# Head projections from products of two-part operands, with ScalarE and VectorE making the parts

**Profile.** One profiled execution on the slowest core, in us unless ns is written; L12 is line 12 of the kernel. 1 busy time (PEld: TensorE's weight loads), 2 busy tenths in 40 slices (PEclk: granted clock), 3 DMA queues, 4 the chain that ended last, 5 costly groups with the idle time before them and its releaser, 6 DMA issues. The chain is left out here.

```text
span 3998.4 us, 74993 instructions
## 1 busy us (share of the span) xinstructions
PE 3688.1 (92%) x30244; PEld 2586.1 (65%) x30244; DVE 2501.5 (63%) x2873; ACT 2061.4 (52%) x3649; POOL 1773.0 (44%) x876
## 2 busy tenths in 40 slices
PE   8999699999999998769996699999998759999998
PEld 6777466666666664469985355555554448888886
DVE  4444778788887884666654777777773553433442
ACT  3222366666666664156662366666665144444442
POOL 0000387778778776011110588888886011111110
PEclk9999799999999999879998799999999879999999
DMA  7666724442442432546653523323211423343341
GB/s 234 228 230 227 178 69 104 104 103 74 106 109 74 106 74 90 182 136 218 209 168 129 146 75 79 80 76 78 77 39 66 165 98 113 112 118 118 108 115 38
DMA packets 289886, 485.19 MB, mean 121 GB/s; under 512 B 23104, under 2 KB 121920, under 8 KB 287552
## 3 DMA queue, kind: packets, MB, share of 16 engines
q1 hardware_dynamic: 273312, 440.39, 37.0%
q0 software_dynamic: 14752, 40.38, 4.3%
q10 hardware_dynamic: 1536, 0.40, 0.1%
HBM read 350.67 MB, written 130.02 MB: 120 GB/s over the span
## 5 line engine op out<-in xcount | busy, mean ns | idle before, releaser
L897 ACT ACTIVATE attn_probs<-attn_low 128x512 f32<-128x512 f32 (+1 forms) x2368 | 1234.3, 595 | 462.7 <-PE attn_low L808 347.2
L938 DVE TENSOR_REDUCE attn_parts<-attn_mx 128x4 f32<-128x2048 f32 x538 | 1232.6, 2291 | 361.5 <-PE attn_mx L780 359.5
L759 POOL TENSOR_TENSOR attn_psums<-attn_psums,attn_probs 128x1024 f32<-128x1024 f32 x536 | 1275.7, 2380 | 65.7 <-ACT attn_probs L897 0.4
L808 PE MATMUL attn_low<-attn_queries,attn_keys 97*128 97x256 f32 (+1 forms) x4736 | 913.3, 310 | 11.7 <-DMA attn_queries<-attn_topT 5.8
L808 PEld LDWEIGHTS attn_low<-attn_queries,attn_keys 97*128 97x128 f32 x4736 | 656.8, 189 | 369.3 <-ACT attn_probs L897 186.7
L825 PE MATMUL attn_low<-attn_probs,attn_values 128*32 128x256 f32 x9472 | 628.5, 383 | 1.4 <-ACT attn_probs L897 1.4
L1622 DVE TENSOR_TENSOR ring_low<-ring_raw,ring_high 128x2048 fp32r<-128x2048 f32 x128 | 293.1, 2292 | 206.9 <-ACT ring_high L1579 206.9
L756 POOL TENSOR_TENSOR attn_psums<-attn_probs 128x1024 f32<-128x1024 f32 x88 | 209.8, 2385 | 366.0 <-ACT attn_probs L897 366.0
L825 PEld LDWEIGHTS attn_low<-attn_probs,attn_values 128*32 128x32 f32 x9472 | 247.4, 109 | 182.4 <-ACT attn_probs L897 1.8
L1536 PE MATMUL ffn_up<-ffn_xH,ring_high 128*128 128x256 f32 (+1 forms) x1024 | 347.7, 340 | 2.7 <-DVE ffn_xL L1628 2.7
L1536 PE MATMUL ffn_up<-ffn_xH,ring_low 128*128 128x256 f32 (+1 forms) x1024 | 348.1, 340 | 0.0
(11 more groups left out here) (180 smaller groups left out, 4425.1 us busy)
## 6 DMA issues: line engine op xcount, KB each, us to landing
ring_raw<-in_L_ffn_W_dram SPq DMA_DIRECT2D x128, 1024.0 KB, 5.4
attn_keys<-l_cross_keys SPq DMA_DIRECT2D x96, 512.0 KB, 6.8
attn_queries<-l_queries SPq DMA_DIRECT2D x48, 512.0 KB, 4.8
l_cross_keys<-proj_high SPq DMA_DIRECT2D x64, 256.0 KB, 2.5
l_cross_keys<-proj_lowp SPq DMA_DIRECT2D x64, 256.0 KB, 3.0
l_cross_values<-proj_vout SPq DMA_DIRECT2D x64, 256.0 KB, 3.1
attn_keysn<-l_cross_keys SPq DMA_DIRECT2D x16, 1024.0 KB, 5.0
attn_values<-l_cross_values SPq DMA_DIRECT2D x32, 512.0 KB, 8.2
```

Source lines behind the costliest of these rows:

```text
L759: pool.tensor_tensor(ps, ps, at, ALU.add).then_inc(added, 1)
L808: mm = pe.matmul(out[:, n0:], KS[b][0:3 * HD + 1, h, kb * P:(kb + 1) * P], QS[b][0:3 * HD + 1, h, job.qb * QB + n0:(job.qb + 1) * QB], sta ...
L897: act.activation(probs[:, m % RING, i // 2, heads, n0:], sc[:, item % SC, :].rearrange("p (h q) -> p h q", q=QB)[:, :, n0:], ACT.Exp, scal ...
L938: op = dve.tensor_reduce(into, seen, AX.X, ALU.max)
```

**Starting point.**

| what | before |
|---|---|
| median of 3 runs | 4007.39 us |
| profiled execution's own time | 4000.16 us |
| its span | 3998.4 us |
| TensorE, VectorE, ScalarE, GpSimd busy in the span | 92%, 63%, 52%, 44% |
| output stage of block 0, stretch 1584 to 1668 us: TensorE, VectorE, ScalarE busy | 80.75, 52.84, 12.57 us |
| output stage of block 1, stretch 3085 to 3170 us: TensorE, VectorE, ScalarE busy | 79.86, 46.02, 12.57 us |
| GpSimd busy in both stretches | 0.00 us |
| granted TensorE clock in 1600 to 1650 and in 3100 to 3150 us | 1.00 |

**Task.**

```python
y = y_self + y_cross          # block 0; block 1 has one attention, so one y
x = x + jnp.tanh(g) * (y @ Wp + bp)
xn = _layernorm(x, axis=-1)
scores = xn @ Ws + bs         # 8 experts; the softmax and top-k follow
...
```

**Patch.** The weight and the attention output are each split into a high part (a copy to the type fp32r) and a low part (the f32 value less its high part, in fp32r). A chunk's product is then three fp32r products, high by high, low by high and high by low, in place of one f32 product. ScalarE makes the high parts and VectorE the low ones. The weight is loaded in four pieces and split piece by piece in the first tile's lead. The next block is added at the first tile of a block, not at the second; its high part is made at the second tile and its low part at the third. The loads of blocks 2 and 3 are issued three tiles earlier. GpSimd gets no work. Left out below are the semaphores' names.

```diff
     part_of = [next(u for u, (n0, n) in enumerate(PARTS) if n0 <= t * P < n0 + n) for t in range(TILES)]
     with Phase(nc, name) as ph:
         wo = ph.sb("wo", [P, C, D])
+        woH, woL = (ph.sb(f"wo{part}", [P, C, D], F32R) for part in "HL")
+        yH, yL = ([ph.sb(f"y{part}{n}", [P, C, BLK], F32R) for n in range(2)] for part in "HL")
         bo = ph.sb("bo", [P, D])
         wr = ph.sb("wr", [P, C, E])
         br = ph.sb("br", [P, E])
...
         bank = [ph.ps(f"bank{n}") for n in range(4)]
         turn = [ph.ps(f"turn{n}", (P, C, P)) for n in range(2)]
         lg = ph.ps("lg", (P, TILES, E))
...
+        wo_in = [ph.sem(f"wo_in{ch}") for ch in range(C)]
         y_in = [ph.sem(f"y_in{u}") for u in range(len(PARTS))]
         res_in = [ph.sem(f"res_in{i}") for i in range(BLOCKS)]
         x_stored = [ph.sem(f"x_stored{s}") for s in range(SLOTS)]
...

             n0, n = PARTS[u]
             return tile[n0 // BLK % 2][:, :, n0 % BLK:n0 % BLK + n]
+
+        FIRST = part_of[TB]

         with nc.Block() as block:
             @block.sync
...
                                  ).then_inc(res_in[i], DMA)

                 load_y(0)
-                sp.dma_start(wo[:, :, :], w_out.rearrange("(c p) n -> p c n", p=P)).then_inc(wo_in, DMA)
+                for ch in range(C):
+                    sp.dma_start(wo[:, ch, :], w_out[ch * P:(ch + 1) * P, :]).then_inc(wo_in[ch], DMA)
                 load_y(1)
                 sp.dma_start(bo[:, :], b_out.partition_broadcast(P)).then_inc(bo_in, DMA)
                 load_res(0)
...
                     if t < TILES:
                         if t % TB == 0 and t // TB + 1 >= 2 and t // TB + 1 < BLOCKS:
                             i = t // TB + 1
-                            if both:
-                                sp.wait_ge(y_sum, part_of[(i - 2) * TB + TB - 1] + 1)
-                            else:
-                                sp.wait_ge(product, (i - 1) * TB)
-                            load_y(part_of[i * TB])
                             sp.wait_ge(summed, (i - 1) * TB)
                             load_res(i)
+                        if t % TB == 1 and t // TB + 2 < BLOCKS:
+                            sp.wait_ge(y_low, part_of[t // TB * TB + TB - 1] + 1)
+                            load_y(part_of[(t // TB + 2) * TB])
                         sp.wait_ge(summed, t + 1)
                         sp.dma_start(dst[t * P:(t + 1) * P, :], xnew[t % SLOTS][:, :]).then_inc(x_stored[t % SLOTS], DMA)
                     if t:
...
             @block.tensor
             def _(pe):
                 def products(t):
-                    if t == 0:
-                        pe.wait_ge(wo_in, DMA)
-                    if both:
-                        pe.wait_ge(y_sum, part_of[t] + 1)
-                    else:
-                        pe.wait_ge(y_in[part_of[t]], DMA)
+                    pe.wait_ge(y_low, part_of[t] + 1)
                     if t >= 4:
                         pe.wait_ge(bank_read, t - 3)
                     n0 = t % TB * P
                     for ch in range(C):
-                        mm = pe.matmul(bank[t % 4][:, :], yt[t // TB % 2][:, ch, n0:n0 + P], wo[:, ch, :],
-                                       start=ch == 0, stop=ch == C - 1)
+                        if t == 0:
+                            pe.wait_ge(wo_low, ch + 1)
+                        for n, (y, w) in enumerate(((yH, woH), (yL, woH), (yH, woL))):
+                            mm = pe.matmul(bank[t % 4][:, :], y[t // TB % 2][:, ch, n0:n0 + P], w[:, ch, :],
+                                           start=ch == 0 and n == 0, stop=ch == C - 1 and n == 2)
                     mm.then_inc(product, 1)

                 def turns(t):
...

             @block.scalar
             def _(act):
+                def split_high(u):
+                    if both:
+                        act.wait_ge(y_sum, u + 1)
+                    else:
+                        act.wait_ge(y_in[u], DMA)
+                    if PARTS[u][0] >= 2 * BLK:
+                        act.wait_ge(product, PARTS[u][0] // P - TB)
+                    act.activation(cut(yH, u), cut(yt, u), ACT.Copy).then_inc(y_high, 1)
+
+                split_high(0)
+                for ch in range(C):
+                    act.wait_ge(wo_in[ch], DMA)
+                    act.activation(woH[:, ch, :], wo[:, ch, :], ACT.Copy).then_inc(wo_high, 1)
+                for u in range(1, FIRST):
+                    split_high(u)
                 for t in range(TILES + 2):
+                    if t % TB == 1 and t < TILES - TB:
+                        split_high(part_of[(t // TB + 1) * TB])
                     if t < TILES:
                         act.wait_ge(var_ready, t + 1)
                         if t >= 2:
...
                 def add_heads(u):
                     dve.wait_ge(y_in[u], 2 * DMA)
                     if PARTS[u][0] >= 2 * BLK:
-                        dve.wait_ge(product, PARTS[u][0] // P - TB)
+                        dve.wait_ge(y_low, part_of[PARTS[u][0] // P - TB - 1] + 1)
                     dve.tensor_tensor(cut(yt, u), cut(yin[0], u), cut(yin[1], u), ALU.add).then_inc(y_sum, 1)
+
+                def split_low(u):
+                    dve.wait_ge(y_high, u + 1)
+                    dve.tensor_tensor(cut(yL, u), cut(yt, u), cut(yH, u).bitcast(F32), ALU.subtract).then_inc(y_low, 1)

                 def begin(t):
                     dve.wait_ge(product, t + 1)
...
                 if b_router is None:
                     dve.memset(br[:, :], 0.0).then_inc(cleared, 1)
                     dve.wait_ge(cleared, 1)
-                if both:
-                    for u in range(part_of[TB]):
+                for u in range(FIRST):
+                    if both:
                         add_heads(u)
+                    split_low(u)
+                    for ch in range(C) if u == 0 else ():
+                        dve.wait_ge(wo_high, ch + 1)
+                        dve.tensor_tensor(woL[:, ch, :], wo[:, ch, :], woH[:, ch, :].bitcast(F32), ALU.subtract
+                                          ).then_inc(wo_low, 1)
                 for t in range(TILES + 1):
                     if t:
                         invert(t - 1)
...
                     if t < TILES:
                         residual(t)
                         moments(t)
-                        if both and t % TB == 1 and t < TILES - TB:
+                        if both and t % TB == 0 and t < TILES - TB:
                             add_heads(part_of[(t // TB + 1) * TB])
+                        if t % TB == 2 and t < TILES - TB:
+                            split_low(part_of[(t // TB + 1) * TB])
                 dve.wait_ge(routed, TILES)
                 dve.wait_ge(wr_in, DMA * (1 if b_router is None else 2))
                 dve.tensor_tensor(logits[:, :, :], lg[:, :, :], br[:, :].unsqueeze(1).to_broadcast([P, TILES, E]), ALU.add
```

More of the change, by code:

```diff
@@ L1000, in out_stage @@
         lg = ph.ps("lg", (P, TILES, E))
-        (wo_in, bo_in, wr_in, y_sum, product, bank_read, summed, stats_ready, var_ready, std_ready, rstd_ready, xn_ready,
+        (wo_high, wo_low, y_high, y_low, bo_in, wr_in, y_sum, product, bank_read, summed, stats_ready, var_ready, std_ready, rstd_ready, xn_ready,
          turned, xT_ready, routed, copied, cleared) = (
-            ph.sem(x) for x in ("wo_in", "bo_in", "wr_in", "y_sum", "product", "bank_read", "summed", "stats_ready",
+            ph.sem(x) for x in ("wo_high", "wo_low", "y_high", "y_low", "bo_in", "wr_in", "y_sum", "product", "bank_read", "summed", "stats_ready",
                                 "var_ready", "std_ready", "rstd_ready", "xn_ready", "turned", "xT_ready", "routed",
                                 "copied", "cleared"))
+        wo_in = [ph.sem(f"wo_in{ch}") for ch in range(C)]
         y_in = [ph.sem(f"y_in{u}") for u in range(len(PARTS))]
```

**After the run.** The kernel needs nearly the same time, 0.4% less.

The changed kernel takes 3993.43 us (median of 14 runs, 3987.58 to 4003.13) against 4008.48 us for the kernel before on the same chips (14 runs). The ratio is 0.996 with a 95% interval of 0.9953 to 0.9967, so 13 to 19 us are gained.

What follows compares the result with a forecast made beforehand. TensorE was taken to set the pace of both output stages at 4.77 us a tile. Gains of 7 us in the second stage and 3 us in the first sum to 10 us: 3997 us, range 3987 to 4006.

Steps and rivals of the forecast that it cites:

- the products on TensorE: Both output stages: twelve fp32r products replace four f32 ones, taking 0.71 us off TensorE's 4.77 us tile, to 4.06.
- The second stage: Second output stage: VectorE at 3.85 us a tile stays under TensorE's 4.06; 11 us over sixteen tiles, counted as 7.
- VectorE's 2.26 us of low part per block: Second output stage: the low part makes VectorE's tile 3.28 + 2.26/4 = 3.85 us, under TensorE's 4.06.
- the wait for the late low part: Second output stage: the next block's first product waits for it; with the first tiles, it cuts 11 us to 7.
- The first stage: First output stage: about 7 us from its blocks, less 3 for the early sum and 1 for the lead: 3 gained.
- the price of VectorE's pieces: First output stage: 4 x 3.28 + 2 x 2.26 = 17.6 us a block, making VectorE the limit in three blocks.
- The lead: Attention to first tile, first output stage: splitting the weight there costs perhaps another 1 us.
- From tile 12 to the logits: Last block of the first output stage: a gain of 2.9 us.
- The early sum: First output stage: the first in-loop sum, moved a tile earlier, holds VectorE 3 us until its data land.
- Slower?: Whole kernel: longer leads and an early sum holding VectorE over 3 us give about 4016 us; chance of slower 0.08.
- The feared lengthening of both leads: Both output stages: four weight pieces and splits on two engines lengthen the leads by several us, in the slower case.

**Why the prediction was right, and where it was off.**

**Main cause: the products on TensorE.** The prediction held that TensorE set the pace of both output stages at 4.77 us a tile, and that twelve fp32r products at 0.234 us would take 0.71 us off each tile. That held from the fifth tile on. Where TensorE still sets the pace after, a tile takes 4.10 us (forecast 4.06). Proof by undoing it alone: with all splits, loads and waits of the change kept and one f32 product per chunk put back, VectorE waits 1.49 us in its plain tiles again, the stages take 100.83 and 97.35 us, and the kernel takes 4010.05 us, ratio to before 0.9999. In the two stages' lengths (193.60 us before, 198.18 with the f32 product, 180.02 after) putting the short products in gives 18.2 us, and the splits and the new order take 4.6 of them back. Net 13.6 us; the timed kernels differ by 15, where 10 were forecast. Most of what the two stages gained beyond the forecast lies in the first.

**The second stage.** Forecast 7 us shorter, measured 7.70. The step that VectorE's 2.26 us of low part per block would stay under TensorE's time held: when two of the three products were left out, its third block fell from 16.58 to 14.48 us. That the sum came out so near is in part luck. The forecast took 11 us for sixteen tiles and some 4 off, for the first tiles and for a wait for the late low part. The first four tiles did gain less (1.30 us), but the wait for the late low part was 0.24 us, once. The stretch from tile 15 to the logits took 0.93 us more than before, at a granted clock of 0.74 against 0.83; in the first stage the same stretch took 1.06 us less, at 0.84 against 0.74. The two nearly cancel.

**The first stage: one step wrong.** Forecast 3 us shorter, measured 5.88. The prediction said that VectorE, with a sum and a low part in each of three blocks, would become the limit there: four tiles of 3.28 us plus two pieces of 2.26, 17.6 us a block, a gain of 1.5. It did not in the two middle blocks. They took 16.67 and 16.56 us, as long as the same blocks of the second stage (16.67 and 16.58), where VectorE has one piece less; TensorE was busy for all but 0.08 us of them, its tiles starting 4.07 to 4.28 us apart as in the last block (4.10), and they gained 4.9 us together in place of 3. What failed is the price of VectorE's pieces. A tile's 3.28 us hold 0.36 us in which VectorE waits for ScalarE's square root. Where a sum or a low part of 2.26 us stands between variance and reciprocal, the root is done meanwhile: after the sum at 1617.23 the reciprocal follows at 1619.42 without a wait, and the next plain tile shows its 0.36 us again at 1622.58. A tile with such a piece takes 4.93 us from bias to bias (1614.56 to 1619.49), not 5.54: 0.36 for the hidden root, the rest since each row starts a little before the last one ends. A plain tile takes 3.17 (1603.29 to 1606.46). Two of each make 16.2 us, an estimate from these rows, just under TensorE's four tiles of 4.10. So TensorE kept the pace, with VectorE a few tenths behind. No run shows VectorE's own time for such a block with TensorE out of the way: with two of three products left out the first of them took 17.04 us, at a granted clock of 0.50 and with TensorE busy for 16.84 of them.

The other terms missed in both directions. The lead, the stretch from the attention to the first tile, was forecast 1 us longer and was 0.54 shorter. From tile 12 to the logits 2.9 us were forecast and 2.88 came, but 1.06 of them in the last stretch, with the clock.

**The early sum.** Forecast: moved one tile ahead of its data, it would hold VectorE 3 us. Measured: 3.10 us. That these would cost the stage about 3 us is less sure. The first four tiles did take 2.43 us more than before, though the prediction had also counted a gain of 1.5 us there, which was not to be had (they took 16.64 us before, not 19.06). But with the sum put back by a tile only 0.7 us came back behind the lead, and the kernel took 3994.29 us against 3993.43: TensorE then waited, its clock fell to the 1.2 GHz level (a granted clock of 0.50), and VectorE waited 2.58 us for its products.

**Slower?** The feared lengthening of both leads by the split weight didn't come: they are 0.54 and 0.61 us shorter. The executions show no cost outside the two stages that could be told from their spread.

**What to carry to other kernels.**

When TensorE sets the pace with f32 products, three fp32r products are worth trying if the parts can be made on engines that wait for it; cost them per block against that engine's wait per block (here 4 x 1.49 us for 2.26 us of low part). When you add work to an engine's chain, look for the waits inside the chain: a piece that stands where the engine waits for another costs less than its length. And moving work ahead of its data makes a wait, but taking that wait out again needn't bring its length back, if another engine's clock falls in between. The same holds for leaving work out to see who sets the pace: look at the granted clock of the stretch first, and at whose rows stand without a gap.

**What was not expected of the hardware.**

With the first sum put back by a tile, a wait of TensorE in the middle of a stage was paid twice. After stretches in which it was busy for 4.25 and then 2.09 of 5 us, the granted clock fell to 0.50 and twelve products took 5.16 us instead of 2.85. With only one of the three products kept, the granted clock stood at 0.50 from 1590 to 1630 us, and a block of the first stage took 17.04 us against 16.67 with all three: there a third of the products, with the turns and scores, kept TensorE busy for 16.84 us.
